# Relations as rows in the GRU cell: four matmuls, one VectorE sum, and plain transposes

## The diff under test

The order of the two steps is turned round. `relations` now comes first: four matmuls (one for each tile) with the turned counts as the stationary operand, 256 columns each, give the relations' share as rows in `p_out`. VectorE then makes `red` in one operation (`add_relations`): the sums times 1/2048 plus `p_out`, read from PSUM. `messages` then turns `red` by eight plain transposes in place of eight fp32 matmuls that start an accumulation. ScalarE's copy of the sums into `red` goes. In the slot TensorE works `relations`, then the slot's last segment, then `messages`, which waits for VectorE's sum (`row_sum`) and takes over the signal that the segment's buffers are free. VectorE does `add_relations` between its last segment and the second `blend`.

```diff
--- before.py
+++ after.py
@@ -1240,9 +1240,9 @@
             "gather_go", "hot_ready", "summed", "added", "added_to", "super_done"))
         xT_in = [m.sem(f"xT_in{u}") for u in range(2)]
         mid_in, x_sum, stored = m.sem("mid_in"), m.sem("x_sum"), m.sem("stored")
-        (copied, counts_low, relT_mm, relT_done, red_mm, high, x_low, r_high, r_low, r_mm, z_mm, in_mm, hn_mm, r_done, z_done,
+        (copied, counts_low, relT_mm, relT_done, rows_mm, row_sum, red_mm, high, x_low, r_high, r_low, r_mm, z_mm, in_mm, hn_mm, r_done, z_done,
          hn, pre, tan, diff, prod, g_done, out_mm, sum_done) = (m.sem(n) for n in (
-             "copied", "counts_low", "relT_mm", "relT_done", "red_mm", "high", "x_low", "r_high", "r_low", "r_mm", "z_mm", "in_mm",
+             "copied", "counts_low", "relT_mm", "relT_done", "rows_mm", "row_sum", "red_mm", "high", "x_low", "r_high", "r_low", "r_mm", "z_mm", "in_mm",
              "hn_mm", "r_done", "z_done", "hn", "pre", "tan", "diff", "prod", "g_done", "out_mm",
              "sum_done"))
         feats = "(k p) n -> p k n"
@@ -1378,21 +1378,24 @@
                             ins.then_inc(super_done, 1)
                     ins.then_inc(relT_mm, 1)
 
-                def messages(n):
-
-                    pe.wait_ge(relT_done, n + 1)
+                def messages(n, after=False):
+
+                    pe.wait_ge(row_sum, n + 1)
                     for b in range(KT):
                         for j in range(TPG):
-                            pe.matmul(p_red[:, b, j * P:(j + 1) * P], red[:, j, b * P:(b + 1) * P],
-                                      keep["ident"][:, :], start=(j == 0), stop=False,
-                                      skip_group_check=True)
+                            ins = pe.transpose(p_red[:, b, j * P:(j + 1) * P], red[:, j, b * P:(b + 1) * P],
+                                               keep["ident"][:, :])
+                            if after and b == 0 and j == 0:
+                                ins.then_inc(super_done, 1)
+                    ins.then_inc(red_mm, 1)
 
                 def relations(n):
 
-                    for b in range(KT):
-                        ins = pe.matmul(p_red[:, b, :], rel3[:, b * P:(b + 1) * P], relT[:, :],
-                                        start=False, stop=True, skip_group_check=True)
-                    ins.then_inc(red_mm, 1)
+                    pe.wait_ge(relT_done, n + 1)
+                    for j in range(TPG):
+                        ins = pe.matmul(p_out[:, j, :], relT[:, j * P:(j + 1) * P], rel3[:, :],
+                                        start=True, stop=True)
+                    ins.then_inc(rows_mm, 1)
 
                 def products(to, n, u, b, sides, col0, done, after=False):
 
@@ -1441,13 +1444,13 @@
 
                 counts(0, 0)
                 pe.wait_ge(rel_split, 2)
+                relations(0)
                 messages(0)
-                relations(0)
                 pe.wait_ge(w_split, 2)
 
                 def slot(g, u, i):
                     e = EARLY[u]
-                    hidden_new(g, u, 0, after=not zeroth(g) and present(g - 1, QC[1 - u] - 1))
+                    hidden_new(g, u, 0)
                     reset_gate(g, u, 0)
                     if e and present(g, 0):
                         segment(IN_C.at(i, u, 0))
@@ -1468,10 +1471,11 @@
                         counts(g + 1, g, after=present(g, e + 2))
                     update_gate(g, u, 1)
                     if not final(g):
-                        messages(g + 1)
                         relations(g + 1)
                     if present(g, e + 3):
                         segment(IN_C.at(i, u, e + 3))
+                    if not final(g):
+                        messages(g + 1, after=present(g, e + 3))
 
                 each_slot(pe, slot)
                 turn_back(LAST, LAST + 1)
@@ -1481,8 +1485,8 @@
                     n = r + (LAST + 1)
                     pe.wait_ge(redo_in, 48 * (r + 1))
                     counts(n, n)
+                    relations(n)
                     messages(n)
-                    relations(n)
                     for b in range(KT):
                         hidden_new(n, 0, b)
                         reset_gate(n, 0, b)
@@ -1494,9 +1498,7 @@
             def _(act):
                 def take(n, g):
 
-                    wait(act, red_mm, n)
-                    act.activation(red[:, :, :], keep["red"][:, bass.ds(g * TPG, TPG), 0:D], ACT.Copy,
-                                   scale=1.0 / PAIR)
+                    wait(act, relT_mm, n)
                     counted = keep["red"][:, bass.ds(g * TPG, TPG), D:RW]
                     act.activation(relc[:, :, 0:RELS], counted, ACT.Copy)
                     act.activation(relc[:, :, 2 * BAND:2 * BAND + RELS], counted, ACT.Copy).then_inc(copied, 1)
@@ -1634,8 +1636,8 @@
                     wait(dve, super_done, c.free)
                     if q == EARLY[u] + 2 and not final(g):
                         dve.wait_ge(counts_low, g + 2)
-                    elif q == 0 and zeroth(g):
-                        dve.wait_ge(counts_low, 1)
+                    if q == 0:
+                        dve.wait_ge(row_sum, g + 1)
                     e = edge[u][:, q, :, :]
                     dve.tensor_tensor(msg[c.place][:, :, 2 * D:MW],
                                       e[:, 2, :].unsqueeze(2).broadcast_to([P, SC, RELS]),
@@ -1661,6 +1663,13 @@
                     dve.wait_ge(copied, n + 1)
                     dve.tensor_tensor(relc[:, :, BAND:BAND + RELS], keep["red"][:, bass.ds(g * TPG, TPG), D:RW],
                                       relc[:, :, 0:RELS].bitcast(F32), ALU.subtract).then_inc(counts_low, 1)
+
+                def add_relations(n, g):
+
+                    wait(dve, red_mm, n)
+                    dve.wait_ge(rows_mm, n + 1)
+                    dve.scalar_tensor_tensor(red[:, :, :], keep["red"][:, bass.ds(g * TPG, TPG), 0:D], 1.0 / PAIR,
+                                             p_out, ALU.mult, ALU.add).then_inc(row_sum, 1)
 
                 def first_late():
 
@@ -1751,6 +1760,7 @@
                     dve.wait_ge(out_mm, n + 1)
                     dve.tensor_tensor(mid, p_out, mid, ALU.add).then_inc(sum_done, 1)
 
+                add_relations(0, 0)
                 low_x(0, 0)
                 low_r(0)
 
@@ -1773,12 +1783,15 @@
                     segment(g, u, i, e + 2)
                     candidate(g, 1)
                     segment(g, u, i, e + 3)
+                    if not final(g):
+                        add_relations(g + 1, g + 1)
                     blend(g, u, 1)
                     if not final(g):
                         low_r(g + 1)
 
                 each_slot(dve, slot)
                 add_rest(flushed)
+                dve.wait_ge(flushed, 1)
                 dve.wait_ge(mid_in, 32 * (LAST + 1))
                 add_mix(LAST)
                 add_gru(LAST)
@@ -1793,6 +1806,7 @@
                     dve.wait_ge(redo_in, 48 * (r + 1))
                     add_mix(n)
                     low_counts(n, g)
+                    add_relations(n, g)
                     low_x(n, 0)
                     low_r(n)
                     for b in range(KT):
```

## The program it belongs to

```python
def _L0_gnn_ref(h, relvectors, w_ih, w_hh, b_ih, b_hh, edge_src, edge_dst, edge_rel):
    msg = h[edge_src] + relvectors[edge_rel]          # 16 relations, 256 features
    red = jax.ops.segment_sum(msg, edge_dst, num_segments=h.shape[0])
    return _gru_cell(red, h, w_ih, w_hh, b_ih, b_hh)

def _gru_cell(x, h, w_ih, w_hh, b_ih, b_hh):
    gi = x @ w_ih.T + b_ih
    gh = h @ w_hh.T + b_hh
    i_r, i_z, i_n = jnp.split(gi, 3, axis=-1)
    h_r, h_z, h_n = jnp.split(gh, 3, axis=-1)
    r = jax.nn.sigmoid(i_r + h_r)
    z = jax.nn.sigmoid(i_z + h_z)
    n = jnp.tanh(i_n + r * h_n)
    return (1.0 - z) * n + z * h

xn = _layernorm(x, axis=-1)
x = x + _L0_gnn_ref(xn, ..., src, dst, edge_type_16) + _L0_mix_ref(xn[None], ...)[0]
x = x + _L0_ffn_ref(_layernorm(x, axis=-1)[None], ...)[0]
```

## Baseline

| | before |
|---|---|
| time, median of 3 runs | 4251.01 us |
| the profiled execution's own time | 4252.35 us |
| its span | 4250.5 us |
| mean granted TensorE clock | 0.988 |
| TensorE matmul busy (PE) | 3943.1 us (93%) |
| VectorE busy (DVE) | 2693.5 us (63%) |
| ScalarE busy (ACT) | 1963.3 us (46%) |
| 1600 to 2250 us, inside the cell's phase: PE / DVE / ACT / POOL busy of 650 us | 598.42 / 452.17 / 185.13 / 429.65 us |
| first and last of the `messages` matmuls (L1386) start at | 1766.8 and 2447.6 us |

### Profiler output for the unedited kernel

One profiled execution on the slowest core, in us unless ns is written; L12 is line 12 of the kernel. 1 busy time (PEld: TensorE's weight loads), 2 busy tenths in 40 slices (PEclk: granted clock), 3 DMA queues, 4 the chain that ended last, 5 costly groups with the idle time before them and its releaser, 6 DMA issues. The chain is left out here.

```text
span 4250.5 us, 74134 instructions
## 1 busy us (share of the span) xinstructions
PE 3943.1 (93%) x21542; PEld 3101.9 (73%) x21543; DVE 2693.5 (63%) x6459; ACT 1963.3 (46%) x3120; POOL 1641.8 (39%) x1585
## 2 busy tenths in 40 slices
PE   0689799999999999799999779999999999999999
PEld 0355466676667766577778668888888888888888
DVE  8555556666666666577777666656565656565655
ACT  5443332322332222232223256666666666666666
POOL 2577577777777777566666300000000000000000
PEclk9999999999999999899999989999999999999999
DMA  7666444444444444355555420000000000000000
GB/s 253 206 202 207 153 129 128 129 134 130 139 130 130 128 130 126 121 164 157 167 158 168 130 71 26 11 20 10 17 14 15 15 15 15 14 17 10 20 10 18
DMA packets 250455, 407.44 MB, mean 96 GB/s; under 512 B 43176, under 2 KB 185840, under 8 KB 250224
## 3 DMA queue, kind: packets, MB, share of 16 engines
q0 software_dynamic: 75072, 205.10, 16.6%
q1 hardware_dynamic: 172304, 195.76, 14.4%
q10 hardware_dynamic: 2848, 4.19, 0.3%
HBM read 326.01 MB, written 78.91 MB: 95 GB/s over the span
## 5 line engine op out<-in xcount | busy, mean ns | idle before, releaser
L632 POOL DMA_INDIRECT mix_msg<-xn_pairs,mix_edge_b x900 | 934.3, 1038 | 302.8 <-issue 281.7
L2190 DVE TENSOR_TENSOR moe_act_lo<-moe_act,moe_act_hi 128x512 fp32r<-128x512 f32 (+1 forms) x800 | 540.3, 683 | 510.6 <-ACT moe_act_hi L2058 508.2
L2058 ACT ACTIVATE moe_act<-moe_ps_h,moe_shift,moe_scale 128x512 f32<-128x512 f32 (+1 forms) x800 | 619.3, 774 | 391.7 <-PE moe_ps_h L1909 351.7
L2058 ACT ACTIVATE moe_act_hi<-moe_ps_h,moe_shift,moe_scale 128x512 fp32r<-128x512 f32 (+1 forms) x800 | 611.6, 764 | 0.0
L1334 POOL DMA_INDIRECT gru_msg<-xn_pairs,gru_edge x412 | 425.2, 1032 | 237.8 <-issue 211.1
L1909 PE MATMUL moe_ps_y<-moe_w_hi,moe_act_hi 128*128 128x256 f32 x1568 | 440.7, 281 | 6.1 <-DVE moe_x L2196 3.3
L1909 PE MATMUL moe_ps_y<-moe_w_lo,moe_act_hi 128*128 128x256 f32 x1568 | 437.8, 279 | 0.0
L1909 PE MATMUL moe_ps_y<-moe_w_hi,moe_act_lo 128*128 128x256 f32 x1568 | 437.4, 279 | 0.0
L2203 DVE SCALAR_TENSOR_TENSOR moe_x<-moe_ps_y,moe_gate,moe_x 128x256 f32<-128x256 f32 x784 | 325.5, 477 | 127.1 <-PE moe_ps_y L1909 127.0
L666 PE MATMUL mix_ps_seg<-mix_msg,mix_hot 128*128 128x272 f16 x1360 | 324.6, 280 | 43.4 <-DVE mix_hot L1019 24.8
L823 PE MATMUL mix_ps_pc<-mix_w,mix_h 128*128 128x256 f32 x1600 | 358.0, 379 | 0.5 <-issue 0.3
(11 more groups left out here) (245 smaller groups left out, 7750.9 us busy)
## 6 DMA issues: line engine op xcount, KB each, us to landing
mix_msg<-xn_pairs,mix_edge_b POOLq DMA_INDIRECT x900
xn_turned<-mix_xT SPq DMA_DIRECT2D x26, 512.0 KB, 4.0
mix_xT<-xn_turned SPq DMA_DIRECT2D x26, 512.0 KB
mix_xn<-xn_rows SPq DMA_DIRECT2D x25, 512.0 KB, 4.3
gru_xT<-xn_turned SPq DMA_DIRECT2D x25, 512.0 KB, 3.7
gru_raw<-in_x SPq DMA_DIRECT2D x25, 512.0 KB, 4.7
gru_raw<-mid_rows SPq DMA_DIRECT2D x25, 512.0 KB, 5.7
all_rows<-gru_raw SPq DMA_DIRECT2D x25, 512.0 KB, 3.4
```

The costliest lines, as they stand in the source:

```text
L632: pool.indirect_dma_start(msg[c.place][:, k, 0:2 * D], None, d["pairs"], bass.IndirectOffsetOnAxis(edge[c.u][:, c.q, 0, k:k + 1], 0)).then ...
L2058: ins = act.activation(t[:, b, 0:tiles * P], p_h[l][b][:, 0:tiles * P], ACT.Relu, scale=scale[:, l, c:c + 1], bias=shift[:, l, c:c + 1])
L2190: dve.tensor_tensor(act_lo[l][e % 2][:, b, 0:tiles * P], act_f[l][:, b, 0:tiles * P], act_hi[l][e % 2][:, b, 0:tiles * P].bitcast(F32), AL ...
```

## Forecast, written ahead of the run

TensorE was taken to bound the cell, busy 598.4 of 650 us. 20 us shed, less 5 for handover waits and 3 for the first group and redo, gave 12 us: 4239 us, range 4229 to 4252.

## On the chip

The edit hardly moved the run time (+0.37%).

The changed kernel takes 4269.45 us (median of 6 runs, 4262.81 to 4271.24) against 4252.15 us for the kernel before (6 runs). The ratio over all runs of both is 1.0037, 95% interval 1.0024 to 1.0050 (it is not the quotient of the two medians). It is slower by about 17 us, where 4239 us and a faster kernel had been forecast. The profiled execution has a span of 4267.4 us against 4250.5.

The account below looks back on a forecast made before the run.

Parts of the forecast that it names:

- 20 us shed: In the cell, TensorE sheds a net 0.8 us a group, over 25 groups 20 us.
- the new handover: TensorE waits for VectorE's sum before the transposes: 0.2 us a group, 5 us, plus 3 us for first group and redo.
- The turn of the sums: In the cell, 16 matmuls taking 1.71 us become eight transposes taking 0.80 us, so a group sheds 0.91 us.
- The 0.1 us that was added for the weight loads: In the cell, four relation matmuls of 256 columns cost 0.1 us more a group than two of 512.
- The slack of the low part of the sums: In the cell, VectorE's low part ends about 1 us later; slack shrinks from 2.4 to about half a microsecond, mostly holding.
- The sum for the cell: Net gain of the change in the cell: 20 - 5 - 3 = 12 us.
- The strongest way to the other side: VectorE late in most slots, TensorE waiting over 1.3 us a group more: 4264 us; slower had chance 0.10.

## Looking back

### Why the prediction was wrong

**The main cause of the measured outcome.** The change shortened TensorE's code ahead of the experts' loop (1,727 instructions, 11 passes) by 300 instructions. With the loop at its new place TensorE fetches the loop's code again on every pass (90 instruction packets of 16 KB over the ten jumps, where there were none) and stalls at each jump back (3.60 us for the jump, where it was 0.22). That costs 27.7 us in a phase that the change does not touch (1766.3 to 1794.0 us), more than the 10.7 us that the change gains in the cell. It is shown from both sides: with 44 idle instructions added to the changed kernel, so that the loop starts at its old place modulo 256, the time fell from 4269.5 to 4242.3 us and the phase to 1766.5 us; with 212 added to the kernel before, which puts its loop where the change had put it, the phase grew to 1795.3 us; and with 256 added to the changed kernel, which leaves the place modulo 256 as it was, the phase stayed long, at 1791.5 us.

**The step that failed** is a term that the prediction put at nothing without a reason: it summed the cell alone (20 us shed, 5 and 3 paid for the new handover) and took the rest of the kernel as unchanged. The experts phase, behind the cell, measured 27.7 us more. A diff that changes the number of instructions of an engine moves all its code behind it.

**The turn of the sums, 0.91 us a group: right.** It had been counted as 1.71 us for 16 matmuls against 0.80 for eight transposes. In the changed kernel the eight transposes take 0.80 us (1988.42 to 1989.22 in one group, 0.79 to 0.85 over the slots). The 0.1 us that was added for the weight loads of four relation products in place of two did not come: from the first relation product to the next work it is 0.48 us (1986.13 to 1986.61), where two took 0.55 (1991.15 to 1991.70).

**The new handover (TensorE waits for VectorE's sum before it can turn it), counted as 5 us for the slots and 3 for the first group and the redo: too low.** TensorE waits 12.7 us in all for VectorE's sum, where 8 were counted. The slots have 6.5 of it: two of them waited 0.85 and 1.39 us, nine about 0.5 and the rest not. VectorE's sum took 1.22 us, as its like did before, but in a slot that waits 1.55 us pass from the end of the relation products to the first transpose (1825.39 to 1826.94), not 1.4. The first group has 4.7 and the redo 1.5. In the first group it is not the bare handover: VectorE's sum stands behind the split of the cell's weights, 3.43 us of VectorE's work, and starts at 1771.91 us, 4.6 us after the first relation product.

**The slack of the low part of the sums (VectorE makes it for the reset gate's products), from 2.4 us to about half a microsecond, and held: right.** In one slot it ended at 1991.42 us, 0.63 us before the first product with the sums (1992.05), and TensorE has no wait for it in the list of its waits.

**The sum for the cell, 12 us: near, with terms off on both sides.** The cell's last sum starts 10.7 us earlier than before (12.8 with 44 idle instructions added), and with the loop's place restored by these 44 the whole kernel takes 4242.3 us, where 4239 was forecast, a ratio of 0.9975 (0.9960 to 0.9990) to the kernel before. Part of the agreement is luck: the handover cost 4.7 us more than counted, and the turn with its relation products saved some 0.15 us a group more, which is 4 us over 25 groups.

**The strongest way to the other side** had been VectorE late in most slots, with TensorE waiting over 1.3 us a group more, at 4264 us. The measured 4269.5 us is 5 us from that number by another mechanism: TensorE waits 12.7 us for VectorE's sum over 25 groups, 0.5 us a group. The agreement of the number says nothing for the mechanism.

**The jump back as such is not the cause, its place is.** The kernel before jumps back ten times too, with 0.12 us from the last product of a pass to the first of the next, and no packet of queue 8 (the one that brings TensorE's code in 16 KB packets) from the first jump to the last. The Trainium skill, "Runtime: NRT & Kernel Launch", section "Instruction fetch mechanics", warns that a taken branch to code outside a window of two blocks forces a fetch before work goes on. In the changed kernel the trace agrees, with nine packets and a jump of 3.60 us a pass; by that rule the loop of 1,727 instructions would stall in the kernel before as well, so here the measurement decides. The same section of the Trainium skill gives TensorE room for 2,048 instructions. An estimate from it: the loop lies in 7 blocks of 256 or in 8, by where it starts, and with one block fetched ahead that makes 8 or 9, of which 8 find room. The traces agree as far as they go: in the loop's first pass queue 8 moves six packets in the two kernels without the stall (the kernel before, and the changed one with 44 more), and seven in the three with it, as if six borders between blocks lay within the loop, or seven; and in the passes behind it none, or nine. No run here tried the edges of the good range, so the rule of 8 blocks is not shown.

**What stays open.** Only two places modulo 256 were tried (129 good, 85 bad, by a count whose start is arbitrary), so how many of the 256 places are good is not known. The three kernels with idle instructions added (44, 212 and 256) would fit any period that divides 256 and not 44, from 8 on; that it is 256 rests on the packets, 16 KB each and six or seven for 1,727 instructions. A pass lost 2.3 to 3.6 us: 1.6 to 2.0 at the jump and the rest within the next 20 products, in two passes with the granted clock at its lower level (0.5) for 3.5 us. Which fetch each of these pauses waits for is not shown. The six executions of the changed kernel with 44 more instructions spread from 4238.69 to 4253.07 us, and the cause of that spread is not known.

### What to carry to other kernels

When a change adds or removes instructions ahead of a long loop, compare the phases that it does not touch before judging it: a gap ended by "issue" at the start of every pass, together with instruction packets that recur each pass, is code being fetched again. The record of the jump itself says it at a glance: 0.22 us here where the code was at hand, 3.3 to 3.9 where it was not. Try the kernel with a few idle instructions ahead of the loop (here 44) before rejecting or accepting a change worth less than a per cent; the same change measured 0.4% slower or 0.25% faster by that alone. A padding goes where its own time is covered, and is priced first: here 0.15 us an instruction, so that 44 hid in a wait of 14 us and 212 did not.

### What the hardware showed that was not expected

- A loop of 1,727 TensorE instructions, once its first pass was through, ran ten more with no packet of code at one place, and at another, 44 instructions away modulo 256, with 90 packets of 16 KB and 2.8 us lost per jump back. The jump back itself took 0.22 us at the one and 3.3 to 3.9 at the other.
- Another instruction queue moved the other way: queue 14 went from 61 packets of 8 KB to 12 in the experts phase with the change, and from 50 to none between the first jump back and the last. The time does not follow it: with 61 the kernel before has no stall, with 12 the changed one has, and the changed kernel with 44 more instructions has 12 and none.
- Increments of a semaphore in TensorE's own list start 0.15 us apart: 212 of them spread over 32.5 us and 256 over 39.2.
- A pause of 1.8 us in a phase that otherwise keeps TensorE busy was twice, of ten times, enough for the granted clock to fall to half for 3.5 us.
